# Graph attention on TensorE: all sixteen heads' scores issued in one piece, the projections in one run, and the other engines' steps reordered around them

## The edit

The scores of a batch are issued in one piece instead of two. TensorE's step before was: scores (first half), queries and keys of the first half, transposed output, scores (second half), queries and keys of the second half, output rows, transposes of the normed rows, values. It becomes: transposed output, scores, values, queries and keys of the first half, transposes, queries and keys of the second half, output rows. The transposes move from `bank_b` to `bank_c`, and the values' weights come first. VectorE's step is reordered: the first half of `biased_max` of batch `t+1` now stands ahead of the second half of `turn_blocks` of batch `t`, and the residual is added one step later, at the front of the step. ScalarE's, GpSimd's and SyncE's steps follow; SyncE stores the output of `t-2` ahead of the block moves instead of that of `t-1` behind them. The prologue's loads, a few waits of the drain and `W_NAMES` are adapted and left out below.

```diff
@@ -270,6 +247,12 @@
                 load_adj(Batch(0, n))
             def step(t, halves):
+                u = t - 2
+                if u.within(B):
+                    store(u)
+                    b = u + 2 * BODY
+                    if b.within(B):
+                        load_x(b, halves)
                 if t.within(B):
                     sp.wait_ge(blocks_turned, t.count(2, 2))
@@ -279,12 +262,6 @@
                         sp.dma_start(prT[t.parity][BLK * j:BLK * j + BLK, i, :, :],
                                      blocks[t.parity][BLK * i:BLK * i + BLK, j, :, :]
                                      ).then_inc(blocks_moved[t.parity], 16)
-                u = t - 1
-                if u.within(B):
-                    store(u)
-                    b = u + 2 * BODY
-                    if b.within(B):
-                        load_x(b, halves)
                 b = t + (BODY + 2)
...
@@ -311,23 +289,19 @@
                     last = pe.matmul(dst, lo_l(k), hi_r(k), start=False, stop=(k == KC - 1))
                 return last
-            def scores(b, chunks):
-                if 0 in chunks:
-                    pe.wait_ge(qk_saved, b.of_pair.count(2, 4))
-                if 0 in chunks and (b - 1).within(B):
+            def scores(b):
+                pe.wait_ge(qk_saved, b.of_pair.count(2, 4))
+                if (b - 1).within(B):
                     pe.wait_ge(biased, b.count(4))
                 tok = slice(b.parity * N, b.parity * N + N)
-                for c in chunks:
+                for c in range(KC):
                     for r in range(R):
                         rows = slice(HD * r, HD * r + HD)
                         last = pe.matmul(quad[r][:, c, :], qk[rows, b.pair_parity, c, 0, tok],
                                          qk[rows, b.pair_parity, c, 1, tok], start=True, stop=True)
-                if KC - 1 in chunks:
-                    last.then_inc(scores_ready, 1)
+                last.then_inc(scores_ready, 1)
             def qk_chunk(b, half, bank):
                 c = 2 * b.parity + half
...
                 last.then_inc(qk_ready, 1)
+            def values(b):
+                hi, lo = h_hi[b.pair_parity], h_lo[b.pair_parity]
+                tok = slice(b.parity * N, b.parity * N + N)
+                product3(bank_c[:], lambda k: hi[:, k, tok], lambda k: lo[:, k, tok],
+                         lambda k: w_hi[0][:, k, :], lambda k: w_lo[0][:, k, :]).then_inc(v_ready, 1)
             def transposed_output(u):
...
@@ -362,44 +342,32 @@
                          lambda k: w_hi[3][:, k, :], lambda k: w_lo[3][:, k, :]).then_inc(rows_ready, 1)
             def step(t, _):
-                b = t + 1
-                if b.within(B):
-                    scores(b, range(KC // 2))
                 u = t - 1
-                b = t + 3
-                if b.within(B):
-                    pe.wait_ge(hT_low, b.of_pair.count(1, 2))
-                    if (u - 1).within(B):
-                        pe.wait_ge(y_done, u.count(1))
-                    elif (b - 1).within(B):
-                        pe.wait_ge(qk_saved, b.count(2, -1))
-                    qk_chunk(b, 0, bank_a)
                 if u.within(B):
                     transposed_output(u)
                 b = t + 1
                 if b.within(B):
-                    scores(b, range(KC // 2, KC))
+                    scores(b)
                 b = t + 3
                 if b.within(B):
-                    if (t + LEAD - 1).within(B):
-                        pe.wait_ge(hT_low, t.count(1, LEAD))
+                    if not (b - 1).within(B):
+                        pe.wait_ge(w_low, 1)
+                    if (b + 1).within(B):
+                        pe.wait_ge(hT_low, b.count(1, 2))
+                    else:
+                        pe.wait_ge(v_saved, b.count(1))
+                    values(b)
+                    if (t - 2).within(B):
+                        pe.wait_ge(y_done, t.count(1, -1))
                     elif (b - 1).within(B):
-                        pe.wait_ge(qk_saved, b.count(2))
-                    qk_chunk(b, 1, bank_b)
-                if u.within(B):
-                    if not (u - 1).within(B):
-                        pe.wait_ge(w_low, 4)
-                    pe.wait_ge(oT_low, u.count(1, 1))
-                    pe.wait_ge(qk_saved, (t + 3).count(2, 1))
-                    output_rows(u)
+                        pe.wait_ge(qk_saved, b.count(2, -1))
+                    qk_chunk(b, 0, bank_a)
                 b = t + LEAD
                 if b.within(B):
...
@@ -408,7 +376,7 @@
                     pe.wait_ge(h_normed, b.count(1, 1))
                     if (t + 3).within(B):
-                        pe.wait_ge(qk_saved, (t + 3).count(2, 2))
+                        pe.wait_ge(v_saved, (t + 3).count(1, 1))
                     elif (b - 1).within(B):
                         pe.wait_ge(hT_low, b.count(1))
@@ -419,14 +387,17 @@
                 if b.within(B):
                     if (b - 1).within(B):
-                        pe.wait_ge(v_saved, b.count(1))
-                    else:
-                        pe.wait_ge(w_low, 3)
-                    hi, lo = h_hi[b.pair_parity], h_lo[b.pair_parity]
-                    tok = slice(b.parity * N, b.parity * N + N)
-                    product3(bank_c[:], lambda k: hi[:, k, tok], lambda k: lo[:, k, tok],
-                             lambda k: w_hi[2][:, k, :], lambda k: w_lo[2][:, k, :]).then_inc(v_ready, 1)
+                        pe.wait_ge(qk_saved, b.count(2))
+                    qk_chunk(b, 1, bank_b)
+                if u.within(B):
+                    if not (u - 1).within(B):
+                        pe.wait_ge(w_low, 4)
+                    pe.wait_ge(oT_low, u.count(1, 1))
+                    pe.wait_ge(qk_saved, (t + 3).count(2, 1))
+                    output_rows(u)
             def transpose_probabilities(t):
...
-                            act.wait_ge(blocks_turned, b.count(2))
+                            act.wait_ge(blocks_turned, b.count(2, -1))
                         else:
                             act.wait_ge(pT_ready, 4 * (b - 1).drained(B) + 4)
+                    if r == 2 and (b - 1).within(B) and (b - 1).drained(B) is None:
+                        act.wait_ge(blocks_turned, b.count(2))
                     if r % 2 == 0:
...
@@ -535,34 +509,32 @@
             def step(t, _):
                 if t.within(B):
                     exponentials(t, (3,))
-                b = t + 2
-                if b.within(B):
-                    save_v(b)
+                u = t - 1
+                if u.within(B):
+                    high_oT(u)
                 if t.within(B):
                     normalise_last(t)
                 b = t + 3
                 if b.within(B):
+                    save_v(b)
+                b = t + 1
+                if b.within(B):
+                    exponentials(b, (0, 1))
+                b = t + 3
+                if b.within(B):
                     save_qk(b, 0, bank_a)
-                u = t - 1
-                if u.within(B):
-                    high_oT(u)
-                b = t + 3
-                if b.within(B):
-                    save_qk(b, 1, bank_b)
-                b = t + 1
-                if b.within(B):
-                    exponentials(b, (0, 1))
                 if (t + LEAD).within(B):
                     high_hT(t + LEAD)
                 b = t + 1
                 if b.within(B):
                     exponentials(b, (2,))
+                b = t + 3
...
@@ -688,37 +660,35 @@
             def step(t, halves):
                 b = t + LEAD
+                if b.within(B):
+                    dve.wait_ge(x_in[b.place], b.of_group.count(4, 16))
                 if t.within(B):
                     turn_blocks(t, 0)
                 if b.within(B):
-                    dve.wait_ge(x_in[b.place], b.of_group.count(4, 16))
+                    statistics(b, halves)
+                    dve.wait_ge(stats_done, b.count(1, 1))
+                if (t - 2).within(B):
+                    residual(t - 2, halves)
+                if b.within(B):
+                    aggregate(b)
                 if t.within(B):
                     reciprocals(t, 1)
-                if t.within(B):
                     live_rows_only(t, 1)
                 if b.within(B):
-                    statistics(b, halves)
-                    dve.wait_ge(stats_done, b.count(1, 1))
+                    norm_rows(b, halves)
+                if (t + 1).within(B):
+                    biased_max(t + 1, 0)
                 if t.within(B):
                     turn_blocks(t, 1)
-                if (t + LEAD).within(B):
-                    aggregate(t + LEAD)
-                u = t - 1
-                if u.within(B):
-                    low_oT(u)
-                if (t + LEAD).within(B):
-                    norm_rows(t + LEAD, halves)
-                b = t + 1
-                if b.within(B):
```

(101 more changed lines are left out.)

## The program it belongs to

```python
h = relu(layernorm(x))                       # x (128, 128, 512)
q, k, v = h @ Wq.T, h @ Wk.T, h @ Wv.T       # split into 16 heads of 32
a = einsum('bhnd,bhmd->bhnm', q, k) * 512 ** -0.5 + (adj + adj)[:, None]
a = where(any(a != 0, axis=-1), a, -inf)
p = softmax(a);  p = where(isnan(p), 0, p)
o = einsum('bhnm,bhmd->bhnd', p, v)          # heads merged
return x + o @ Wo.T
```

## The kernel as it stood

| | before |
|---|---|
| time, median of 3 | 1925.71 us (1925.57 to 1929.84) |
| span of the profiled execution | 1922.6 us |
| PE busy | 1863.3 us (97%), 17968 instructions |
| PE weight loads busy | 1608.2 us (84%) |
| DVE busy | 1687.0 us (88%) |
| ACT busy | 1326.9 us (69%) |
| POOL busy | 537.0 us (28%) |
| mean granted TensorE clock | 0.994 |

### Profiler output for the unedited kernel

One profiled execution on the slowest core, in us unless ns is written; L12 is line 12 of the kernel. 1 busy time (PEld: TensorE's weight loads), 2 busy tenths in 40 slices (PEclk: granted clock), 3 DMA queues, 4 the chain that ended last, 5 costly groups with the idle time before them and its releaser, 6 DMA issues.

```text
span 1922.6 us, 52786 instructions
## 1 busy us (share of the span) xinstructions
PE 1863.3 (97%) x17968; PEld 1608.2 (84%) x17968; DVE 1687.0 (88%) x2564; ACT 1326.9 (69%) x5259; POOL 537.0 (28%) x776
## 2 busy tenths in 40 slices
PE   7899999999999999999999999999999999999996
PEld 6788888888888888888888888888888888888885
DVE  5889988988988899889889889988898998899885
ACT  4666776776677677667767766776776677677665
POOL 1232222233222223323222332322232232223221
PEclk9999999999999999999999999999999999999998
DMA  4344443444444344444434434443443444344431
GB/s 140 81 117 112 111 118 108 111 116 110 111 112 117 108 112 115 110 112 111 117 108 111 115 111 112 112 116 108 112 115 110 112 112 116 109 111 116 111 93 39
DMA packets 153439, 211.32 MB, mean 110 GB/s; under 512 B 38208, under 2 KB 54592, under 8 KB 153408
## 3 DMA queue, kind: packets, MB, share of 16 engines
q1 hardware_dynamic: 153408, 210.92, 39.7%
HBM read 46.14 MB, written 33.55 MB: 41 GB/s over the span
## 4 chain that ended last, share of the span: by engine, by line
PE 38%; DVE 38%; issue 15%; ACT 5%; POOL 1%; DVEq 1%; DMA 1%; SPq 0%; POOLq 0%
DVE a L667 13%; PE bank_a L309 7%; DVE negmax L674 7%; PE bank_a L311 6%; PE bank_a L310 6%; PE bank_o L356 5%; DVE absmax L679 5%; DVE y L625 3%; DVE blocks L654 3%; DVE h_lo L611 3%; PE quad L327 2%; ACT pr L521 2%; ACT o_hi L515 2%; PE bank_b L309 2%; PE bank_b L311 2%
## 5 line engine op out<-in xcount | busy, mean ns | idle before, releaser
L489 ACT ACTIVATE pr<-a,negmax 128x128 f32<-128x128 f32 x2048 | 792.9, 390 | 12.7 <-DVE negmax L674 8.3
L790 POOL TENSOR_TENSOR pr<-pr,inv_live 128x512 f32<-128x512 f32 x384 | 394.4, 1041 | 1124.8 <-DVE inv_live L641 1124.8
L654 DVE STREAM_TRANSPOSE blocks<-pr 128x1024 f32<-128x1024 f32 x250 | 310.6, 1242 | 93.1 <-ACT pr L521 92.2
L489 ACT ACTIVATION_READ_ACCUMULATOR pr<-a,negmax 128x1 f32 x2048 | 387.2, 189 | 0.0
L498 ACT COPY qk<-bank_b 128x512 f32<-128x512 f32 x128 | 75.2, 588 | 391.8 <-PE bank_b L311 391.8
L667 DVE SCALAR_TENSOR_TENSOR a<-quad,adj 128x512 f32<-128x512 f32 x512 | 327.3, 680 | 0.1
L674 DVE TENSOR_REDUCE negmax<-a 128x8 f32<-128x1024 f32 x256 | 312.4, 1220 | 8.8
L679 DVE TENSOR_REDUCE absmax<-a 128x8 f32<-128x1024 f32 x256 | 309.8, 1210 | 0.3 <-issue 0.3
L309 PE MATMUL bank_c<-w_hi_v,h_hi 128*128 128x512 f32 x512 | 212.4, 415 | 0.0
L521 ACT ACTIVATE pr<-pr,inv_live 128x128 f32<-128x128 f32 x512 | 164.1, 391 | 69.1 <-DVE inv_live L641 69.1
L309 PE MATMUL bank_a<-w_hi_o,o_hi 128*128 128x512 f32 x512 | 202.4, 395 | 4.6 <-DVE o_lo L618 4.6
(11 more groups left out here) (67 smaller groups left out, 4150.9 us busy)
## 6 DMA issues: line engine op xcount, KB each, us to landing
prT<-blocks SPq DMA_DIRECT2D x2000, 64.0 KB, 2.0
xs<-in_x SPq DMA_DIRECT2D x128, 256.0 KB, 2.8
out<-y SPq DMA_DIRECT2D x128, 256.0 KB, 2.1
adjs<-in_adj SPq DMA_DIRECT2D x128, 64.0 KB, 2.4
pr<-in_L_gnn_Wq SPq DMA_DIRECT2D x1, 1024.0 KB, 7.0
a<-in_L_gnn_Wk SPq DMA_DIRECT2D x1, 1024.0 KB, 9.3
blocks<-in_L_gnn_Wv SPq DMA_DIRECT2D x1, 1024.0 KB, 11.4
prT<-in_L_gnn_Wo SPq DMA_DIRECT2D x1, 1024.0 KB, 9.4
```

Of the source, the lines that this page charges most:

```text
L489: last = nc.scalar.activation(pr[:, i, :], a[:, i, :], ACT.Exp, bias=negmax[:, b.parity, i:i + 1], scale=1.0, accum_out=sums[:, b.parity, ...
L654: nc.vector.transpose(blocks[b.parity][:, :, heads, :].rearrange("p j h q -> p h j q"), pr[:, heads, :].rearrange("p h (j m) -> p h j m", ...
L790: nc.gpsimd.tensor_tensor(pr[:, heads, :], pr[:, heads, :], inv_live[:, b.parity, heads].unsqueeze(2).to_broadcast([P, KC, N]), ALU.mult). ...
```

## Measured

New time over old: 1.2569, so slower.

| | before | after |
|---|---|---|
| time, median | 1926.41 us (1925.57 to 1929.84, 4 runs) | 2422.41 us (2414.32 to 2427.03, 4 runs) |
| ratio | | 1.2569, 95% interval 1.2544 to 1.2594 |
| span of the profiled execution | 1922.6 us | 2421.0 us |
| PE busy | 1863.3 us (97%) | 2010.9 us (83%) |
| DVE busy | 1687.0 us (88%) | 1776.5 us (73%) |

A forecast was written before the change was run, and what follows sets the result against it. TensorE bounds the kernel before; afterwards a loop through four engines does. Growth of 3.3 us a step over 125 steps adds 410 us, giving 2335; about 0.2 us a step for the clock makes 2360 us, range 2270 to 2520.

The forecast's parts named there:

- That TensorE bounded the kernel before: Steady stretch: TensorE 1479.8 of 1500 us busy, 14.6 us a step; after the change, idle over 3 us every step.
- The loop's length: Serial path through four engines, transposed output to landing of block moves: 17.7 us; step grows 3.3 us, adding 410 us.
- hand-overs: Passing work between engines around the loop: estimated to lift its length from 17.7 to 17.9 us.
- the term taken too high: Both halves of the scores on TensorE, within the loop: 2 x 0.73 = 1.46 us.
- The clock: TensorE's granted clock may sink after idling: outputs and scores up to 2.5 us longer; about 0.2 us a step added.
- What the change removes: On TensorE, one float32r/float32 switch per step, estimated 0.2 us, and part of a short wait; alone about 25 us.
- The other side: SyncE's moves issue faster without competition, so the loop does not bind: about 1900 us; faster was given 0.04.

## Looking back

### Why the prediction was right

- **Main cause of the outcome.** The change closes a loop through four engines, and the loop became the length of a step. VectorE's second block transpose of batch t, which the sixteen block moves need, was put behind the first biased maximum of t+1; that needs all scores of t+1, which stand on TensorE behind the transposed output of t-1, which waits for the moves of t-1. The kernel went from 1926.4 to 2422.4 us. With only those two VectorE operations back in their old order it took 2079.0 us: 343 of the 496 us. In the kernel before, with TensorE's old order, putting the second block transpose behind the first biased maximum (and the aggregate of the statistics behind the output's low part) made 2557.3 us of 1926; its loop also took in the output's low part and the norm, so it shows the kind of loss and not its size.
- **That TensorE bounded the kernel before, at 14.6 us a step, and that it would not after: right.** In 1500 us of the kernel after, TensorE waited 81 times for the block moves, 240.5 us in all or 2.97 a step (forecast: over 3), and not once in the kernel before.
- **The loop's length, forecast at 17.7 us and 17.9 with hand-overs: 17.49 us at full clock.** In one round of the trace: transposed output 1.09, scores 1.17, bias and maximum 2.45, block transpose 1.26, issues and landing 11.52. The scores were the term taken too high: sixteen matmuls took 0.73 us, but thirty-two 1.15, not 2 x 0.73. The 0.2 us for hand-overs was not needed beside these pieces, which contain them.
- **The clock, forecast as about 0.2 us a step: mis-sized.** Steps averaged 18.52 us (1500 us by 81), 1.03 more than the round at full clock. Transposed output and scores alone make that difference: together they took 3.22 us on average over the 81 rounds, and 2.18 in the eleven at full clock. In one slow round the granted clock was 0.54, and they took 3.74 us. TensorE's idle stretch lies right ahead of the part of the loop that it carries itself, so the lower clock falls where it costs most. That term makes about 129 us of the loss (125 x 1.03) and the loop at full clock about 356 (125 x 2.85), where 25 and 410 were forecast. The two errors, 104 us too little and 54 too much, partly cancel, and about 11 us of the loss belong to neither; that 2360 us came as near to 2422 as it did is partly luck.
- **What was not seen: a second loop behind the first.** ScalarE's eviction of the transposed output was put ahead of the last normalisation, which the block transpose also needs. With the two VectorE operations back in their old order this one sets 15.8 us a step (one round of the chain of waits), and it accounts for about 150 of the 153 us that remain. The prediction did not need it, since the longer loop hid it.
- **What the change removes, forecast as 0.2 us a step: about 0.1.** TensorE's busy time per step, in a run at full clock with its new order, is 14.34 us against 14.44 before; that the removed switch is the reason was not tested by itself. The part never reached the total: with the new order of TensorE and the others rearranged in three ways the kernel took 2065.5, 2358.2 and 2004.7 us. The last is, by its trace, bound by a ring of 15.4 us on VectorE, ScalarE and GpSimd, and whether the new order of TensorE can be had without such a cost was not shown.
- **The other side, that the moves are issued faster when nothing competes: wrong.** Sixteen issues took 10.02 us, as before (10.03). With twelve on SyncE and four on ScalarE TensorE no longer waited for the moves, but ScalarE's own work came later, and the kernel took 2297.6 us.

### What to carry to other kernels

In a software pipeline over several engines in order, price each moved operation by the loops that it closes and not by the busy time it adds: follow what the moved operation waits for round to itself, add the durations, and compare the sum with a step. A long chain that was hidden (here 11.5 us of serial DMA issue and landing) may only start from something that does not itself depend on the chain's last result; one exchange of two neighbours breaks that. Expect a loop behind the loop: every run here that opened one met the next, at 15.3 to 18 us a step, so lay out all rings of a step before reordering, each with its waits.

### What the runs showed of the hardware that was not expected

In the kernel after, VectorE's norm (a tensor_scalar of 128x512) took twice its time. From the page (busy us and mean ns of one, then the idle time before it):

```profile
L576 DVE TENSOR_SCALAR hn<-xs,moments,rstd 128x512 f32 (+1 forms) x128 | 151.7, 1185 | 79.3 <-POOL rstd L775 79.3
```

GpSimd's normalisation of the probabilities (1.04 us) runs beside it in this kernel. The trace has 128 norms: the 123 that overlap that normalisation took 1.21 us on average, the first five, which do not, 0.57. Two experiments that leave GpSimd's order as in the kernel after show the same two times. In the kernel before, and in the four experiments with GpSimd's normalisation ahead of rstd, no norm overlapped it, and it took 0.56 to 0.58 us on average. No run changed this overlap alone. Not every operation of VectorE is slowed in this way: in a step of the kernel before a tensor_reduce of 128x1024 took 1.21 us beside that normalisation and 1.21 without it. The longer norm cost nothing in the kernel after, since VectorE then waited for the scores anyway, 2.9 us in a step on average.
